# Six more filling products on TensorE around the softmax of a conditioned two-layer kernel

**Profiler page.** The page is one execution under the profiler, slowest core; times in us unless marked ns, Lnnn a source line. Parts: engine busy times, 40 slices in busy tenths (PEclk is TensorE's granted clock), DMA queues, the critical chain, the costliest instruction groups (busy, mean ns, idle before and its releaser), DMA issues.

```text
span 292.3 us, 5297 instructions; the slowest of 8 cores (291.3 to 292.3 us)
## 1 busy us (share of the span) xinstructions
PE 286.3 (98%) x1699; PEld 278.7 (95%) x1699; DVE 163.7 (56%) x522; ACT 60.9 (21%) x139; POOL 100.8 (35%) x144
## 2 busy tenths in 40 slices
PE   7999999999999999999999999999999999999995
PEld 7799998999999999999999999999999999999994
DVE  0489526775658393825376574564736537275261
ACT  2559602111302021104641001010010101001000
POOL 3198930382534374143609630030302103030210
PEclk9999999999999999999999999999999999999999
DMA  6998391646044223847662490945929267320412
GB/s 172 299 322 294 100 337 65 147 116 151 8 123 112 84 72 96 192 154 161 150 139 94 95 200 29 190 83 117 173 79 177 49 168 131 81 65 0 144 74 73
DMA packets 30187, 38.85 MB, mean 133 GB/s; under 512 B 10496, under 2 KB 21328, under 8 KB 30160
## 3 DMA queue, kind: packets, MB, share of 16 engines
q1 hardware_dynamic: 29872, 38.04, 51.0%
q10 hardware_dynamic: 288, 0.47, 0.7%
HBM read 30.11 MB, written 8.40 MB: 132 GB/s over the span
## 4 chain that ended last, share of the span: by engine, by line
PE 95%; DVE 2%; issue 2%; DVEq 0%; POOL 0%; ACT 0%; POOLq 0%; ACTq 0%
PE psB L1016 61%; PE psT L995 10%; PE psB L1042 8%; PE psB L1117 7%; PE psT L979 5%; PE psT L1049 2%; DVE Wlo L741 1%; DVE Y L704 0%; PE psB L1094 0%; DVE Ylo L726 0%; PE psB L1029 0%; PE psT L1058 0%; DVE mixbuf L796 0%; DVE outb L765 0%; ACT Yhi L547 0%
## 5 line engine op out<-in xcount | busy, mean ns | idle before, releaser
L1016 PE MATMUL psB<-Whi,Yhi 128*128 128x384 f32 (+1 forms) x336 | 82.4, 345 | 0.0
L1016 PE MATMUL psB<-Wlo,Yhi 128*128 128x384 f32 (+1 forms) x336 | 80.4, 339 | 0.0
L1016 PE MATMUL psB<-Whi,Ylo 128*128 128x384 f32 (+1 forms) x336 | 80.2, 339 | 0.0
L1016 PEld LDWEIGHTS psB<-Whi,Ylo 128*128 128x128 f32 x336 | 61.2, 188 | 0.0
L1016 PEld LDWEIGHTS psB<-Whi,Yhi 128*128 128x128 f32 x336 | 59.9, 189 | 1.4
L1016 PEld LDWEIGHTS psB<-Wlo,Yhi 128*128 128x128 f32 x336 | 61.1, 189 | 0.1
L444 POOL TENSOR_TENSOR res<-res,bias 128x256 f32<-128x256 f32 x32 | 23.0, 750 | 94.2 <-DMA res<-x_scratch 94.2
L891 DVE STREAM_TRANSPOSE HT<-weighted_low 32x32 f32<-32x32 f32 x176 | 35.6, 202 | 2.2
L765 DVE TENSOR_TENSOR outb<-psB,res 128x512 f32<-128x512 f32 (+1 forms) x33 | 20.8, 669 | 27.1 <-PE psB L1042 27.1
L422 POOL TENSOR_TENSOR Wlo<-stage,Whi 128x290 fp32r<-128x290 f32 (+1 forms) x28 | 28.2, 1041 | 15.8 <-DVE weighted_low L880 9.1
L995 PE MATMUL psT<-taps,conv_x 128*128 128x128 f32 x256 | 31.1, 275 | 0.0
(11 more groups left out here) (126 smaller groups left out, 285.8 us busy)
## 6 DMA issues: line engine op xcount, KB each, us to landing
stage<-in_l0w SPq DMA_DIRECT2D x8, 580.5 KB, 13.4
stage<-in_l1w SPq DMA_DIRECT2D x8, 580.0 KB, 9.8
x_scratch<-outb SPq DMA_DIRECT2D x8, 512.0 KB, 4.1
conv_x<-x_scratch SPq DMA_DIRECT2D x16, 256.0 KB, 7.7
res<-x_scratch SPq DMA_DIRECT2D x8, 512.0 KB, 7.2
conv_x<-x_scratch SPq DMA_DIRECT2D x16, 254.0 KB, 9.0
out<-outb SPq DMA_DIRECT2D x7, 512.0 KB, 3.9
Xraw<-in_x SPq DMA_DIRECT2D x6, 512.0 KB, 5.8
```

What stands on the lines that cost most here:

```text
L1016: last = mm(psB[:, 3 * par + b, 0:cols], y, w[:, k, BANK0[b]:BANK0[b] + cols], start=(k == 0 and y is yh and w is Whi), stop=(k == KT - 1 ...
```

**Old kernel.**

- time, median of 3 runs: 294.31 us (293.85 to 294.46)
- time of the profiled execution: 293.81 us
- span of its slowest core (core 1): 292.3 us
- spans of its eight cores: 291.3 to 292.3 us
- mean granted TensorE clock: 1.000 on core 1, 0.988 on the seven others
- busy on core 1: PE 98%, DVE 56%, POOL 35%, ACT 21%
- the chain that ended last: PE 95%, DVE 2%, issue 2%

**Task.**

```python
def _L0_cond_ref(x, embedding, W0, b0, W1, b1, W2, b2, weight, bias_k):
    h = jax.nn.gelu(embedding @ W0 + b0, approximate=False)
    h = jax.nn.gelu(h @ W1 + b1, approximate=False)
    att = jax.nn.softmax((h @ W2 + b2) / T, axis=-1)
    agg_w = jnp.einsum('bk,koi->boi', att, weight[..., 0])
    agg_b = att @ bias_k
    out = jnp.einsum('boi,bih->boh', agg_w, x) + agg_b[:, :, None]
    return out
...
x = x + _L0_ffn_ref(_L0_cond_ref(x, ...), ...)   # base product, gate, low-rank experts
x = x + _L1_ffn_ref(_L1_cond_ref(x, ...), ...)   # grouped convolution, then the same kind of layer
```

**Change tried.** Behind the product of the logits TensorE issues nine filling products where it issued five, and two more are issued between the product that makes the bias rows and the first mixing product of tile 0. Nothing else differs.

```diff
@@ -1068,7 +1068,7 @@
                 last = mm(logits[:, a, :], hidden1[:, a * STEPS:(a + 1) * STEPS], w2s, start=False, stop=True,
                           skip_group_check=True)
             last.then_inc(mm_cond, 1)
-            keep_busy(5, unread)
+            keep_busy(9, unread)
             pe.wait_ge(consts, 3)
             pe.wait_ge(dve_cond, 5)
 
@@ -1088,6 +1088,7 @@
             keep_busy(2, unread)
             pe.wait_ge(dve_cond, 6)
             mm(arow_bank, att_turned, bias_diag[0:2 * MODES, :], start=True, stop=True).then_inc(mm_cond, 1)
+            keep_busy(2, unread)
             mix(0, 0)
             pe.wait_ge(dve_cond, 7)
             for n in range(2):
```

**Effect.** The kernel needs nearly the same time, 0.24% more.

The changed kernel takes 294.71 us (median of 20 runs), the kernel before 294.20 us (median of 20). The ratio is 1.0024, with a 95% interval of 1.0013 to 1.0036: the change costs about 0.7 us of 294 by this ratio, or 0.5 us by the two medians. Two of the 20 runs before, at 325 and 328 us, fell in a slower state of the chip and are left out of the ratio. The profiled execution took 294.85 us.

What follows compares the result with a forecast made beforehand. The slowest core was taken to decide: core 0's kind gains about 0.5 us, core 1 loses about 1.2 and regains about 1.1 us, near 0. The forecast was 294.31 - 0.2 = 294.1 us, range 293.3 to 295.5 us.

Steps and rivals of the forecast that it cites:

- The delay itself: Softmax wait, core 1: four more filling products cost 2.0 us at the slow pace, about 1.2 us if its clock lifts.
- the delay is paid back in full: Core 1, behind the filling: products then run at full pace and give about 1.1 us back, near 0 in sum.
- both gaps: Core 0: TensorE's 0.97 us idle for the softmax and 0.97 us before the first mixing product, mostly filled, about 0.1 us delay.
- the clock would stay up: Core 0: granted clock, falling to 0.50 within 12 to 14 us, probably stays up; products before row copy some 0.6 us earlier.
- such a core would win about 0.5 us: Cores like core 0: gain about 0.5 us; the rest of the 3.4 us that the clock costs is not won.
- VectorE limits this stretch: Cores like core 0: VectorE is the busy engine, 2.00 of 2.00 us at 18 to 20 us.
- took 0.2 us off the kernel's time: Whole kernel: the slowest core decides, so 294.31 - 0.2 = 294.1 us was expected.
- The prediction's way to the other side: A core stays slow through all nine products, the softmax's products start 2.0 us late, and the time is about 296.0 us.

**Why the prediction was wrong.**

The forecast was 294.1 us, 0.2 us faster, and the kernel took 294.71 us, 0.5 us slower than its 294.20 us before. The time lies within the range of 293.3 to 295.5 us, but on the other side of the time before. The error is in the sign.

**The main cause.** On some cores, other ones in each execution, TensorE is still at the slow pace when it comes to the filling products, and four more of them hold back the products behind the softmax. In the profiled execution these late cores were three of eight; by the spans of all 20 runs, about three in ten (46 of 160 at or above 292.4 us). The products behind the softmax started at 11.26 to 11.59 us on the three late cores, where they had started at 10.28 us, and those cores ended at 292.9 to 293.3 us, where the slowest core before ended at 292.3 us. The slowest core is the kernel's time. With the nine products alone, without the two ahead of the mixing, the kernel was 0.39% slower than before (interval 0.25% to 0.53%), and with thirteen in place of nine, and the two, 0.57% slower (0.43% to 0.71%), so the further four are enough to cost the time.

**The delay itself was sized rightly.** The prediction said that nine products would delay the late kind of core by about 1.2 us, as its pace would rise on the way. Measured: 1.31 us on the slowest core (10.28 to 11.59 us), 0.98 and 1.27 us on the two others, and the pace did rise on the way, at about 10.3 to 11 us.

**The step that failed: the delay is paid back in full.** It said that the faster products behind would return about 1.1 us, "near 0" in sum. Between the slowest cores of the two kernels TensorE did return 0.93 us: VectorE's copy of the bias row came only 0.38 us later (15.19 to 15.57 us). That already leaves a loss. Then VectorE's stretch from that copy to the first `Y` of tile 1 grew from 8.82 to 9.36 us, and this I had taken as fixed. Net: 0.92 us later at that `Y`, and 1.0 us at the end.

The return was also counted for one kind of late core only. The slowest core before stayed at the slow pace until about 21 us, so it had much to gain. A second late core of the same execution reached the full pace with five filling products, at about 10.5 us. It copied its bias row at 14.56 us and ended at 291.8 us. Against that core the changed kernel's slowest had got back 0.30 of the 1.31 us at the copy and lost it again in VectorE's stretch: the first `Y` of tile 1 came 1.29 us later (23.64 to 24.93 us).

The growth of the stretch is contention between VectorE and GpSimd. GpSimd makes three sums for the mixing matrix of tile 1. They follow the mixing matrix of tile 0, which the pace of TensorE hardly moves: it is used 2.8 us behind the start of the softmax's products at the full pace and 2.9 us behind it on the slowest core before. The row copy, though, comes earlier at the full pace. So VectorE's split of the first weights, which stands behind that copy, starts at another point of GpSimd's sums. On the slowest core before 0.18 us of the second sum was left, and the split took 1.41 us; after the change 0.42 us of the first sum was left, and it took 1.64 us. With two of GpSimd's sums left out it took 1.36 us and the stretch 8.77 us on a core that was just as late. The Trainium skill, "SBUF — State Buffer", section "Who interferes with whom", says that a VectorE instruction with two SBUF inputs and a GpSimd instruction that reads SBUF contend for a shared interface, and that the order in which they are issued decides which of them is held up. The trace agrees that both lose: the second sum, 0.45 us where it began ahead of the split, took 1.40 us on the late core. In the kernel before the two met as well, and it was the third sum that took 1.26 us in place of 0.32.

**The early cores gained next to nothing.** It said that both gaps would be filled at a cost of 0.1 us, that the clock would stay up, and that such a core would win about 0.5 us. The first is right: on such a core nine products took 2.27 us and the softmax's products followed at 9.49 us, 2.34 us behind the start of the filling; before, it was 2.35 us, with idle time in it. The clock stayed up on two of the five early cores and fell on three. Yet the two ended at 291.2 us and the three at 291.2 to 291.4 us, where early cores before had ended at 291.3 to 291.8 us. Where the clock stayed up, the row copy came 0.6 to 0.9 us earlier than where it fell, but VectorE's stretch was 9.35 us in place of 8.84 to 9.08, and on one of them TensorE idled 1.63 and 1.73 us for VectorE. That VectorE limits this stretch was said in the prediction; that its own instructions would get longer was not.

**And the gain stood on cores that do not set the time.** The prediction took 0.2 us off the kernel's time, though by its own sum the slowest core came out at zero and only the others won. A gain on the cores that end first can't lower the time of the one that ends last.

**The two parts do not add.** The two products ahead of the mixing, alone, cost 0.14% (0.05% to 0.23%). On a core that stays at the slow pace they took 1.01 us where 0.28 us were idle, and the mixing started 0.66 us later. Behind nine products the pace has risen, they fit, and they keep the clock up through the mixing. Both parts together cost 0.24% (0.13% to 0.36%) and the nine alone 0.39% (0.25% to 0.53%); the intervals overlap, so that the two are worth something there is likely and not shown.

**What stays open.** With GpSimd's two sums left out the whole program took 294.57 us against 294.14 us before, ratio 1.0010 (0.9997 to 1.0023), so what the contention is worth in the kernel's time is not settled. Nor is it shown why a core comes late to the full pace. One of the 20 runs of the changed kernel took 296.68 us, with two cores at 294.8 and 295.2 us. The prediction's way to the other side, a core that stays at the slow pace through all nine products, put the time at about 296.0 us and may be what happened there; no such core was profiled.

**What to carry to other kernels.**

A filling product is free only where its engine idles at the pace it has at that moment: price it at the slow pace, on the core that ends last, and expect it to be twice as long there. Time that TensorE wins ahead of another engine's busy stretch has to be followed through that stretch, as work that comes earlier can meet a third engine's work and take longer. Sum a change for each kind of core apart, and let only the slowest kind decide the forecast.

**What the runs showed of the hardware.**

- The granted clock of the profile reads 1.00 on the late cores while their products run at half the pace. In the changed kernel nine filling products took 2.27 us on an early core (0.126 us for each of the 18 instructions); before, five took 2.50 us on a late core (0.25 us each), with the clock column at 1.00 throughout. So the reading of 1.00 as 2.4 GHz, given with the profile before, does not hold in this opening; there the pace is to be read from durations.
- TensorE began at 1.90 to 1.91 us on all cores of the two kernels, but the pace rose between about 5 and 6.7 us on the early ones and between about 10 and 11 us on four of the five late ones. On the fifth, the slowest core of the kernel before, it rose only at about 21 us, though TensorE had been busy without a gap until 12.9 us. The Trainium skill, "TensorE: Matmul & The Clock Gate", Part 1, says that the chip's watch on activity runs freely and does not restart with a kernel, so that the point of change differs from run to run, by about 500 ns either way. The traces agree that it differs, but by far more than that.
- VectorE's split of the first weights takes 1.36 us when it starts while none of GpSimd's sums runs, and longer the more of a running sum is left when it starts: 1.41 us with 0.18 us left, 1.53 us with 0.30 us, 1.62 us with 0.39 us and 1.64 us with 0.42 us. The sum that comes next then takes 1.26 to 1.65 us, where it needs 0.45 us (the second) or 0.32 us (the third) alone.
- VectorE's whole stretch went with how long before the row copy GpSimd had begun its work on that matrix. With 0.7 us between them it took 9.35 to 9.38 us on all such cores of the changed and the thirteen-product kernel but one (9.65 us); with 1.4 to 1.5 us, 8.75 to 8.84 us; with 2.05 us, 8.76 us.
